# A fused model kernel: half of an edge sort is done on VectorE inside an earlier attention stage

## What was changed

The edges are loaded at the start of layer 1's attention. A list of 247 steps (four that make the keys, 220 for the sizes 2^1 to 2^10, one product with signs and 22 for the size 2^11) is spread over the head slots 0 to 246, one VectorE instruction at the end of each. Where a pass took two instructions of the two directions each (four of 128x512 keys) or two of 128x1024, each of these is now a step of its own. The keys, sorted in runs of 2048, are stored to an internal DRAM tensor from the sync queue. The last stage loads them instead of the edge lists and starts with the sign product ahead of size 2^12. The instructions themselves keep their shapes.

```diff
@@ -702,6 +702,10 @@
         nmax = [sb(f"nmax{c}", [TP, NT]) for c in two]
         den = [sb(f"den{c}", [TP, NT]) for c in two]
         acc = [sb(f"acc{c}", [TP, NT, C]) for c in two]
+        W = 1 << FREE_BITS
...
@@ -709,6 +713,8 @@
         load_all(nc, ctx, "a1", [
             (wq2[0:C, :, :], A["L1_attn_wq2"]), (wq[0:C, :], A["L1_attn_wqT"]), (wkv[0:C, :], A["L1_attn_wk2"]),
             (wv[:, :], A["L1_attn_wkv"][C:2 * C, :]), (wo[:, :], A["L1_attn_woH"]),
+            (srci[:, :], A["L3_ffn_edge_index"][0, :].rearrange("(p n) -> p n", p=128)),
+            (dsti[:, :], A["L3_ffn_edge_index"][1, :].rearrange("(p n) -> p n", p=128)), (signs[:, :], k["signs"]),
             (rope[:, :], k["rope"]), (fold[:, :], k["fold"]), (mask[:, 0:TP], k["window"][:, 0, 0:TP]), (mask[:, TP:3 * TP], k["window"][:, 1, :])] + [
             (w[q * C:(q + 1) * C, :], col(A[f"L1_attn_{n}_norm_w"])) for w, n in ((wn, "q"), (wn2, "k")) for q in range(2)],
             [(vs[c][:, :, :, :], 1.0) for c in two] + [(xT[c][C:128, :], 1.0) for c in two] + [
...
@@ -733,6 +739,7 @@
 
         y_done, roped, s_done, maxed, nmaxed, exped = sem("y_done"), sem("roped"), sem("s_done"), sem("maxed"), sem("nmaxed"), sem("exped")
         turned, pT_done, pv_done, inverted, summed, added = sem("turned"), sem("pT_done"), sem("pv_done"), sem("inverted"), sem("summed"), sem("added")
+        stepped, runs_stored = sem("runs_stepped"), sem("runs_stored")
         quarters = [(t, q) for t in range(NT) for q in range(2)]
         pp = Chain([sem("prepare_pe")], ["turn", "q0", "q1", "q2", "q3", "k", "k_turn", "fold", "v0", "v1", "v2", "v3"])
         pa = Chain([sem("prepare_act")], ["xT", "sq0", "sq1", "sq2", "sq3", "k_sq", "root", "kd", "v0", "v1", "v2", "v3"])
@@ -757,6 +764,9 @@
             def _(sp):
                 for n in (PE, AC, DV):
                     sp.sem_inc(n, 1)
+                sp.wait_ge(stepped, len(steps))
+                sp.dma_start(k["runs"], keys[0][:, :]).then_inc(runs_stored, 16)
+                sp.wait_ge(runs_stored, 16)
 
             @block.tensor
             def _(pe):
@@ -1013,6 +1023,8 @@
                             if not (last and c == 1):
                                 for name in DV_AT.get(n, ()):
                                     prepare(b + 1, 1 - c, name)
+                            if u < len(steps):
+                                sort_runs(v, u, steps, keys, srci, dsti, signs, stepped)
 
                 def end(u):
                     peak(u - 1, NH - 1, 1)
...
@@ -2353,7 +2364,46 @@
-def sort_edges(nc, keys, srci, dsti, signs, ident):
+def run_steps():
+
+    steps = [("key", n, 0, 0) for n in range(4)]
+    for size in range(1, FREE_BITS + 1):
+        if size == FREE_BITS:
+            steps.append(("sign", 0, 0, 0))
+        for bit in range(size - 1, -1, -1):
+            steps += [("pass", size, bit, sub) for sub in range(2 if size == FREE_BITS else 4)]
+    return steps
+
+
+def sort_runs(v, n, steps, keys, srci, dsti, signs, stepped):
+
+    kind, size, bit, sub = steps[n]
+    bits = [kk[:, :].bitcast(I32) for kk in keys]
+    passes = sum(1 for s in steps[:n - sub] if s[0] == "pass" and s[3] == 0)
+    held = passes % 2
+    if sub == 0 and n and not (kind == "key" and size == 1):
+        v.wait_ge(stepped, n)
+    if kind == "key":
+        if size < 2:
+            e, top = ((srci, M - 1), (dsti, M))[size]
+            ins = v.tensor_scalar(e[:, :], e[:, :], float(top), None, ALU.min)
+        elif size == 2:
+            ins = v.tensor_scalar(bits[1], dsti[:, :], PAYLOAD_BITS, KEY_BASE, ALU.logical_shift_left, ALU.bitwise_or)
+        else:
+            ins = v.tensor_tensor(bits[0], bits[1], srci[:, :], ALU.bitwise_or)
+    elif kind == "sign":
+        ins = v.tensor_scalar(keys[held][:, :], keys[held][:, :], signs[:, 0:1], None, ALU.mult)
+    elif size == FREE_BITS:
+        x, z = (keys[c][:, :].rearrange("p (b d w) -> p b d w", d=2, w=1 << bit) for c in (held, 1 - held))
+        ins = v.tensor_tensor(z[:, :, sub, :], x[:, :, 0, :], x[:, :, 1, :], ALU.max if sub else ALU.min)
+    else:
+        way, side = divmod(sub, 2)
+        x, z = (keys[c][:, :].rearrange("p (b r i d w) -> p b r i d w", r=2, d=2, w=1 << bit, i=1 << (size - 1 - bit))[:, :, way] for c in (held, 1 - held))
+        ins = v.tensor_tensor(z[:, :, :, side, :], x[:, :, :, 0, :], x[:, :, :, 1, :], ALU.max if side != way else ALU.min)
+    ins.then_inc(stepped, 1)
+
+
+def sort_edges(nc, keys, signs, ident):
 
 
     W = 1 << FREE_BITS
...
@@ -2388,25 +2437,18 @@
 
             @block.vector
             def _(v):
-                bits = [kk[:, :].bitcast(I32) for kk in keys]
-                v.tensor_scalar(srci[:, :], srci[:, :], float(M - 1), None, ALU.min)
-                v.tensor_scalar(dsti[:, :], dsti[:, :], float(M), None, ALU.min).then_inc(shifted, 1)
-                v.wait_ge(shifted, 1)
-                v.tensor_scalar(bits[1], dsti[:, :], PAYLOAD_BITS, KEY_BASE, ALU.logical_shift_left, ALU.bitwise_or).then_inc(shifted, 1)
-                v.wait_ge(shifted, 2)
-                v.tensor_tensor(bits[0], bits[1], srci[:, :], ALU.bitwise_or).then_inc(stepped, 1)
-                count, held, n = 1, 0, 0
-
-                def exchange(lo, hi, a, b, falling=False):
-                    v.tensor_tensor(lo, a, b, ALU.max if falling else ALU.min)
-                    return v.tensor_tensor(hi, a, b, ALU.min if falling else ALU.max)
-
-                for size in range(1, SORT_BITS + 1):
-                    if size > FREE_BITS - 1:
+                count, held, n = 0, 0, 0
+
+                def exchange(lo, hi, a, b):
+                    v.tensor_tensor(lo, a, b, ALU.min)
+                    return v.tensor_tensor(hi, a, b, ALU.max)
+
+                for size in range(FREE_BITS + 1, SORT_BITS + 1):
+                    if count:
                         v.wait_ge(stepped, count)
-                        v.tensor_scalar(keys[held][:, :], keys[held][:, :], signs[:, size - FREE_BITS:size - FREE_BITS + 1], None,
-                                        ALU.mult).then_inc(stepped, 1)
-                        count += 1
+                    v.tensor_scalar(keys[held][:, :], keys[held][:, :], signs[:, size - FREE_BITS:size - FREE_BITS + 1], None,
+                                    ALU.mult).then_inc(stepped, 1)
+                    count += 1
                     if size > FREE_BITS:
                         v.wait_ge(turned, 2 * n + 2)
                         v.tensor_copy(keys[1 - held][:, half:W].rearrange("p (b w) -> p b w", b=2), ps[:, (n % 2) * 4 + 2:(n % 2) * 4 + 4, :]).then_inc(stepped, 1)
@@ -2423,14 +2465,8 @@
                         v.wait_ge(moved, n)
                     for bit in range(min(size, FREE_BITS) - 1, -1, -1):
                         v.wait_ge(stepped, count)
-                        if size >= FREE_BITS:
-                            x, z = (keys[c][:, :].rearrange("p (b d w) -> p b d w", d=2, w=1 << bit) for c in (held, 1 - held))
-                            ins = exchange(z[:, :, 0, :], z[:, :, 1, :], x[:, :, 0, :], x[:, :, 1, :])
-                        else:
-                            for way in range(2):
-                                x, z = (keys[c][:, :].rearrange("p (b r i d w) -> p b r i d w", r=2, d=2, w=1 << bit, i=1 << (size - 1 - bit))[:, :, way]
-                                        for c in (held, 1 - held))
-                                ins = exchange(z[:, :, :, 0, :], z[:, :, :, 1, :], x[:, :, :, 0, :], x[:, :, :, 1, :], falling=way == 1)
+                        x, z = (keys[c][:, :].rearrange("p (b d w) -> p b d w", d=2, w=1 << bit) for c in (held, 1 - held))
+                        ins = exchange(z[:, :, 0, :], z[:, :, 1, :], x[:, :, 0, :], x[:, :, 1, :])
                         ins.then_inc(stepped, 1)
                         count, held = count + 1, 1 - held
                 assert (count, held) == at["end"]
...
@@ -2569,9 +2604,7 @@
                 at0 = sb("at0", [128, 1], I32)
                 whole = M // 128
                 load_all(nc, ctx, "ei", [
-                    (srci[:, :], A["L3_ffn_edge_index"][0, :].rearrange("(p n) -> p n", p=128)),
-                    (dsti[:, :], A["L3_ffn_edge_index"][1, :].rearrange("(p n) -> p n", p=128)),
-                    (signs[:, :], k["signs"]), (falls[:, :], k["falls"].to_broadcast([128, CH])), (kd[:, :], k["node_keys"]), (plus[:, :], k["spare"]),
+                    (keys[0][:, :], k["runs"]), (signs[:, :], k["signs"]), (falls[:, :], k["falls"].to_broadcast([128, CH])), (kd[:, :], k["node_keys"]), (plus[:, :], k["spare"]),
                     (brow[:, 0:whole, :], drows[0:whole * 128, :].rearrange("(t p) n -> p t n", p=128)),
                     (brow[0:M - whole * 128, whole, :], drows[whole * 128:M, :])],
                     [(brow[:, whole, :], 0.0), (same[:, :], 0.0), (none[:, 0:RUN], 0.0), (none[:, RUN:REC], NEG), (before[:, :], -1.0)])
@@ -2585,7 +2618,7 @@
```

(17 more changed lines are left out.)

## The computation

```python
# layer 1: 16 query heads, one key/value head
q = _rmsnorm(_rope(q), q_norm_w)
k = _rmsnorm(_rope(k), k_norm_w)
mask = (cols <= rows) & (rows - cols <= WINDOW)
scores = jnp.einsum('bqgtd,bqgsd->bqgts', q, k) * scale
scores = jnp.where(mask[None, None, None], scores, NEG)
attn = jax.nn.softmax(scores, axis=-1)
out = jnp.einsum('bqgts,bqgsd->bqgtd', attn, v)
...
# layer 3: edge_index is an input of shape (2, 262144)
src = jnp.concatenate([edge_index[0], loops])
dst = jnp.concatenate([edge_index[1], loops])
a_src = (h * att_src).sum(-1)
a_dst = (h * att_dst).sum(-1)
e = jax.nn.leaky_relu(a_src[src] + a_dst[dst], negative_slope=0.2)
e_max = jax.ops.segment_max(e, dst, num_segments=M)
ee = jnp.exp(e - e_max[dst])
denom = jax.ops.segment_sum(ee, dst, num_segments=M)
alpha = ee / (denom[dst] + 1e-16)
msg = h[src] * alpha[:, :, None]
agg = jax.ops.segment_sum(msg, dst, num_segments=M).reshape(M, HEADS * NUM_EXPERTS) + b_gat
```

## Where the time went without the edit

| what | value |
|---|---|
| time, median of 3 | 13870.44 us (13870.17 to 13876.11) |
| the profiled execution | 13867.26 us, span 13865.4 us |
| busy over the span | PE 9359.3 us (68%), DVE 8477.1 us (61%), ACT 5323.7 us (38%), POOL 2229.3 us (16%) |
| layer 1's attention, reciprocals of L977 | 512 of them, from 1488.8 to 2983.9 us; VectorE idle before them 490.0 us, 486.6 of it until TensorE's blend (L816) |
| the sort's exchanges, L2401 and L2402 | 226 each, from 10304.4 to 10802.3 us |

### Profiler output for the unedited kernel

One profiled execution on the slowest core, in us unless ns is written; L12 is line 12 of the kernel. 1 busy time (PEld: TensorE's weight loads), 2 busy tenths in 40 slices (PEclk: granted clock), 3 DMA queues, 4 the chain that ended last, 5 costly groups with the idle time before them and its releaser, 6 DMA issues. The chain is left out here.

```text
span 13865.4 us, 173167 instructions
## 1 busy us (share of the span) xinstructions
PE 9359.3 (68%) x41773; PEld 6063.9 (44%) x41773; DVE 8477.1 (61%) x30632; ACT 5323.7 (38%) x12786; POOL 2229.3 (16%) x2261
## 2 busy tenths in 40 slices
PE   2696899976959999999999999998941010000100
PEld 2585677754844444444444444446931010000000
DVE  7656666656767888888888888876658411111112
ACT  2463466642435555555555555554520000000000
POOL 0000000000000000000000000000000577777774
PEclk6797899987979999999999999998965555555555
DMA  0000000000004333333333333330010342222222
GB/s 5 4 1 2 5 1 1 1 3 2 1 16 99 95 94 98 93 94 97 93 94 98 94 93 98 94 98 18 1 24 0 56 24 21 21 22 21 26 23 38
DMA packets 452719, 614.34 MB, mean 44 GB/s; under 512 B 167338, under 2 KB 420803, under 8 KB 431582
## 3 DMA queue, kind: packets, MB, share of 16 engines
q1 hardware_dynamic: 377058, 564.22, 16.8%
q0 software_dynamic: 74592, 38.28, 4.7%
HBM read 368.03 MB, written 43.76 MB: 30 GB/s over the span
## 5 line engine op out<-in xcount | busy, mean ns | idle before, releaser
L1800 PE MATMUL pm_out<-pm_w,pm_tab 128*128 128x484 f32 x8192 | 4016.1, 571 | 0.5 <-DVE pm_w L2044 0.2
L1905 ACT ACTIVATE pm_e<-pm_sums 128x484 f32<-128x484 f32 x4096 | 2316.1, 573 | 1523.9 <-PE pm_sums L1815 1521.8
L2044 DVE SCALAR_TENSOR_TENSOR pm_w<-pm_sums,pm_e 128x484 f32<-128x484 f32 x4096 | 2655.2, 649 | 145.5 <-ACT pm_e L1905 129.0
L2708 POOL DMA_INDIRECT g_got<-gat_sources,ed_idx x2048 | 1982.8, 968 | 690.8 <-issue 674.5
L1800 PEld LDWEIGHTS pm_out<-pm_w,pm_tab 128*128 128x128 f32 x8192 | 1560.4, 192 | 968.4 <-issue 623.5
L2716 PE MATMUL g_ps<-k_ident,g_xs 121*128 121x121 f32 x32 | 10.6, 435 | 2502.5 <-DVE g_xs L2832 2502.5
L1815 PE MATMUL pm_sums<-pm_mv,pm_pick 96*128 96x484 bf16 x4096 | 1517.3, 371 | 43.7 <-DVE pm_w L2044 23.2
L2845 DVE TENSOR_TENSOR g_e<-g_got,g_b 128x512 f32<-128x512 f32 x16 | 11.1, 692 | 1815.1 <-DMA g_got<-gat_sources,ed_idx 1815.0
L2716 PEld LDWEIGHTS g_ps<-k_ident,g_xs 121*128 121x128 f32 x32 | 5.1, 181 | 2505.5 <-DVE g_xs L2832 2505.5
L113 POOL TENSOR_TENSOR xn<-h,s_st 121x1024 f32<-121x1024 f32 x1 | 2.9, 2940 | 5478.4 <-DVE s_st L94 5478.4
L2777 ACT ACTIVATE g_ex<-g_ex 128x1024 f32<-128x1024 f32 x16 | 16.9, 1056 | 2176.8 <-DVE g_ex L2860 2176.8
(11 more groups left out here) (560 smaller groups left out, 18568.0 us busy)
## 6 DMA issues: line engine op xcount, KB each, us to landing
pm_tab<-in_L_ffn_tables SPq DMA_DIRECT2D x128, 2048.0 KB, 8.3
pm_mv<-pm_parts SPq DMA_DIRECT2D x3072, 60.5 KB, 2.4
g_got<-gat_sources,ed_idx POOLq DMA_INDIRECT x2048, 2.6
pm_gb<-pk_threshold_rows SPq DMA_DIRECT2D x128, 242.0 KB, 7.8
gat_running<-g_rec SPq DMA_DIRECT2D x16, 1536.0 KB, 5.7
gat_expert_rows<-g_y SPq DMA_DIRECT2D x32, 242.0 KB
g_y<-gat_expert_rows SPq DMA_DIRECT2D x4, 1936.0 KB
gat_heads<-ed_same SPq DMA_DIRECT2D x4, 1024.0 KB
```

The source lines that it names most:

```text
L1800: pe.matmul(out[:, hd % 2, 0:CHUNK], tab[hd % 2][:, t, :], w[:, t % NW, :], start=(t == 0), stop=(t == KT - 1)).then_inc(used, 1)
L1905: a.activation(e[:, t % NW, :], sums[:, t % NB, 0:CHUNK], ACT.Exp).then_inc(exp_ready, 1)
L2044: v.scalar_tensor_tensor(out=w[:, t % NW, :], in0=sums[:, t % NB, 0:CHUNK], scalar=0.0, in1=e[:, t % NW, :], op0=ALU.is_gt, op1=ALU.mult). ...
L2708: g.indirect_dma_start(got[c][:, w, :], None, rows, bass.IndirectOffsetOnAxis(ap=idx[:, i * W + w:i * W + w + 1].bitcast(U32), axis=0)).th ...
```

## Forecast, written ahead of the run

TensorE was taken to bound layer 1's attention, and VectorE alone the removed part of the last stage. The terms summed as 13870.4 - 174.3 - 1 + 23 = 13718 us, with a range of 13698 to 13775 us.

## Measured

Change in run time: -1.2%.

The changed kernel took 13704.35 us (median of 4 runs, 13701.09 to 13714.83) against 13870.31 us for the kernel before on the same chip: 166 us less, ratio 0.9879 with a 95% interval of 0.9864 to 0.9894.

A forecast was written before the change was run, and what follows sets the result against it.

The forecast's parts named there:

- What bounds layer 1's attention: Layer 1's attention: TensorE sets the pace, busy 711.72 of 752 us; VectorE is free in pieces of 0.95 us per head slot.
- The removal: Last stage: 174.3 us of VectorE work on the path to the end goes, and one edge load fewer saves perhaps 1 us.
- The overflow of small steps: Layer 1's attention: small steps run 0.2 us over in one slot and 0.6 us in another, about 15 samples, 12 us.
- The long steps: Layer 1's attention: each of the 27 longer steps runs 0.3 us over its slot's gap, 8 us together.
- The loads: Layer 1's attention: two 1 MB loads and the later stage start add up to 3 us.
- The strongest way to the other side: Layer 1's attention: gaps are needed slack, each step costs its whole duration, 187 us return, 13883 us; chance of slower 0.015.

## Review

### Why the prediction was right, and which of its terms were off

**The main cause.** The first half of the edge sort, 174 us of VectorE work in the last stage with no other engine at work beside it, was taken off the path, and the same work was put into time in which VectorE waited anyway. Both halves were measured alone. With the exchange passes of the sizes up to 2^11 left out and nothing in their place, the kernel took 13707.28 us against 13876.27, 169 us less. With the steps added to layer 1's attention and the last stage left as it was, it took 13886.48 us against 13876.27, 10 us more for 186 us of VectorE instructions (220 of 0.69 us on average, 22 of 1.22, one of 1.28, and the key steps). Together that is 159 us less. The kernel without the passes kept the key steps and the first sign product, 7.3 us that the change removes as well, which makes it 166 us, and the changed kernel was 166 us faster (13704.35 against 13870.31). That the two agree so closely is within the scatter of each.

**What bounds layer 1's attention: right.** The prediction said that TensorE sets the pace and that VectorE is free in small pieces ahead of the wait for the blend. In 13 samples with one small step per slot VectorE's busy time rose from 396.62 to 519.12 us and the stretch took 610.46 us, 610.76 before. VectorE's wait for the blend fell by the time of the steps (90.8 to 33.6 us in six samples), and TensorE's wait for VectorE stayed at 7.1 us.

**The removal: right, slightly small.** Forecast were 174.3 us and 1 us for a load; the trace shows 177.1 us, since VectorE's wait for loads and zeroing also fell from 27.65 to 24.83 us. The traces agree, with 0.69 and 1.23 us, except for the four exchanges of the first size, whose operands are every fourth key and which took 1.04 to 1.10 us; why is not shown. They add that two of the short ones follow each other at 0.60 us.

**The overflow of small steps: mis-sized, 0 us instead of 12.** The prediction added 0.2 us for the slot behind the residual add and 0.6 us for the one that inverts the roots, in each of about 15 samples. The first starts its reciprocal 0.10 us late and the second 0.41 us late, and the next slot gives this back each time. Behind the second, TensorE waits 0.97 us for ScalarE's exponentials whether VectorE is late or not, and VectorE had 1.56 us of idle time. The overflow should have been summed over the slots up to the next wait for another engine, and not slot by slot.

**The long steps: the mechanism right, 6.3 us instead of 8.** The prediction let each of the 27 longer steps overflow its slot's gap by 0.3 us. The kernel lost 1.8 us in the first sample, 1.3 of them behind the four key steps and the rest behind the exchanges of the first size, which the prediction read at 0.69 us like all 220 and which take 1.08 to 1.10. It lost 4.5 us in the two samples with the sign product and the 22 exchanges of 128x1024 (49.46 and 48.94 us instead of 46.95). As predicted, the single gap decides: an exchange of 1.22 us made a slot 0.33 us longer where the gap had been 0.71 us, and cost nothing where it had been 1.31 us. The sum over a sample doesn't decide it: in the second of these samples VectorE idled for 11.15 us, and the 2.0 us were lost in the seven slots with steps, where it was busy for 20.36 of 20.85 us.

**The loads: 0 us instead of up to 3.** From the stage's first preset to its first row copy it is 35.07 us before and after, with 2 MB more to load; the normalisation beside them is what that time waits for.

**Not foreseen: 8.2 us of lowered clock.** The profiled execution of the changed kernel lost 1.65 us in each of five samples in which no step runs, in stretches like one of 3.9 us with a granted clock of 0.56. They are not a cost of the change that has been shown: with no steps at all in this stage one such stretch still appeared (48.61 us in one sample), and with the same code in this stage another execution had three, not five. Nor is it shown that the change has no part in them: the kernel before had none, and those three fell in the same samples as the first three of the five, so the shifts by the steps may have brought them about. All of these came in the slot where TensorE had just waited 0.97 us for ScalarE; but it waits so in every sample, and most pass without a dip. The Trainium skill (TensorE: Matmul & The Clock Gate, "What's actually happening") says that the unit that sets the clock runs free and is not started anew by the kernel, so that its changes fall differently from run to run. The differing counts agree with that; no run here shows the unit itself. What decides which sample is hit stays open.

**The strongest way to the other side: wrong as a whole, right in its condition.** It was that the gaps are slack that the pipeline needs, so that each step costs its whole duration and the kernel takes 13883 us. At the place that was chosen it does not hold. It half holds one place further up: with the same steps between the accumulation and the rope product the kernel took 13811.52 us, 107 us more than the changed kernel and 0.42 us per step of 0.60, while VectorE still idled for 73.2 us in six samples. And the room ends: with two small steps per slot, each such sample took 50.16 us instead of 46.95, VectorE was busy for 292.01 of 301.19 us, and the kernel took 13729.63 us, 25 us more than the changed kernel.

**The rest of the ledger: scatter.** Between the two profiled executions, 4.6 us ahead of layer 1's attention and 6.0 us behind it lie in code that the change doesn't touch. Four other executions reached the first row copy of this attention at 1449.81 to 1454.28 us (1449.36 in the kernel before, 1453.94 in the changed one). From its last row copy to the last stage's presets it was 7380.4 us before and 7386.4 in the changed kernel, 7387.3 with nothing but the passes left out and 7379.7 with the steps ahead of the rope product, so this doesn't follow the steps either. Without the scatter and the clock dips the ledger would read 177.1 - 6.3 = 171 us; the median of the runs shows 166.

**How good the forecast was.** The median of 13704.35 us lies 14 us below the 13718 that were forecast. The errors of the terms have one sign: 12 us for small steps and 3 for loads that cost nothing, 1.7 on the long steps, and 1.8 on the removal, 18.5 in all. That the profiled execution, with 13714.83 us, lies within 4 us of the forecast is luck: 8.2 us of clock dips and 10.6 us of scatter stand where these terms were.

### What to carry to other kernels

Work that depends on inputs alone, and keeps one engine busy alone at the end of a program, can be cut into single instructions and laid into an earlier stage that another engine bounds: 247 instructions of 0.69 to 2.3 us cost about 6 us here and freed 177. Three things decide it. The filler's back-to-back time plus the engine's own work per sample must stay under the pace of the bounding engine (own work 396.62 / 13 = 30.5 us; with 16 x 0.60 us that stayed under 46.95 and was free, with 32 x 0.60 us it was not). No single piece may overflow its gap by much in several slots running (1.22 us in gaps of 0.71 us cost 0.33 us a slot, in a sample that had 11.15 us of VectorE's time to spare). And the filler must stand right ahead of the wait for the bounding engine, behind everything that engine is waiting for. An overflow in one slot costs nothing if the next wait for another engine is longer.

### What the hardware showed

Idle time that lies in pieces of a microsecond could be used almost without loss: 208 VectorE instructions in 208 slots changed a stretch of 610 us by less than 0.4 us, and TensorE's and ScalarE's busy times in it by less than 2 us. One shape had two prices: an exchange of 128x512 took 0.69 us, and 1.04 to 1.10 us in the first size, whose operands are every fourth key. And TensorE's granted clock can fall for 3 to 4 us in a stage that keeps it busy for 95% of the time, at a cost of about 1.65 us each. Between the rise at the stage's start and its last slots it did so five times in the changed kernel, three, two, two and one times in the four executions of the variants, and never in the one of the kernel before. In eleven of these thirteen TensorE had just waited 0.96 to 0.97 us for ScalarE; the other waits were 1.95 us (for a rope product behind two key steps in one slot) and, with the steps ahead of the rope product, 0.36 us.
